# Three-bank rings in attention, carries on VectorE and a fifth GpSimd product in the scan stage

### What does this kernel compute?

```python
def step(h, inps):                      # scan, per token; D_INNER 128, D_STATE 16, forward and backward
    dt_t, B_t, C_t, u_t = inps
    dA = jnp.exp(dt_t[:, :, None] * A)
    h = dA * h + dt_t[:, :, None] * B_t[:, None, :] * u_t[:, :, None]
    y = jnp.einsum('bdn,bn->bd', h, C_t)
    return (h, y)
...
scores = jnp.einsum('bhtd,bhsd->bhts', q, k) / jnp.sqrt(jnp.float32(HD))   # 4 heads, 2 KV heads, HD 16
scores = jnp.where(causal[None, None], scores, jnp.float32(-1e+30))
att = jax.nn.softmax(scores, axis=-1)
y = jnp.einsum('bhts,bhsd->bhtd', att, v)
```

### Which lines change?

Scan stage: five states of a unit (2, 5, 8, 11, 14) get their product du*B from GpSimd, where four did (2, 6, 10, 14). The carry copies go from ScalarE to VectorE, each placed behind a product and ahead of the scan that waits for that product. The scan's wait on the carries is counted two units back. Attention: `ST` becomes three buffers of one bank, one for each head of a step, and the exponential of a step becomes two instructions of half the width, each releasing its own bank; `MX` becomes three banks. The semaphores count halves.

```diff
-    ON_POOL = (2, 6, 10, 14)
+    ON_POOL = (2, 5, 8, 11, 14)
...
                     load_c(w, 6)
+                    load_b(w, 4)
...
-                        if n >= 4 and u < U - 2:
-                            keep_carry(w, u, n - 4)
-                        if n < 4 and 0 < u < U - 1:
-                            keep_carry(w - 1, u - 1, S - 4 + n)
...
-                    if u > 0:
-                        dve.wait_ge(car_r, (carries(b, u, n - KB) if n >= KB else carries(b, u - 1, n + S - KB)) + CAR_0)
+                    if u > 1:
+                        dve.wait_ge(car_r, carries(b, u - 2, n) + CAR_0)
...
+                def keep_carry(w, u, n):
+                    if u < U - 2:
+                        dve.wait_ge(h_r, w * S + n + 1 + H_0)
+                        dve.tensor_copy(carry[u % 2][:, n:n + 1], hs[n % KB][:, N - 1:N]).then_inc(car_r, 1)
...
                             input_term(w, u, n)
+                            if n == 0 and u > 0:
+                                keep_carry(w - 1, u - 1, S - 1)
+                            if n > 1 and n - 1 in ON_POOL:
+                                keep_carry(w, u, n - 2)
+                            if n > 0:
+                                keep_carry(w, u, n - 1)
...
+    RING = 3
+    def ring(par, i, n):
+        return (par * n + i) % RING
+    def back(par, i, n):
+        wrapped = 2 * n % RING
+        return RING if par or i >= wrapped else wrapped
...
-        ST = [ctx.enter_context(nc.psum_tensor(f"at_ST{k}", [P, 2, 512], F32)) for k in range(2)]
-        MX = [ctx.enter_context(nc.psum_tensor(f"at_MX{k}", [P, 512], F32)) for k in range(2)]
+        ST = [ctx.enter_context(nc.psum_tensor(f"at_ST{k}", [P, 512], F32)) for k in range(RING)]
+        MX = [ctx.enter_context(nc.psum_tensor(f"at_MX{k}", [P, 512], F32)) for k in range(RING)]
...
-                    pe.wait_ge(mx_r, m + 1)
+                    k, d = ring(par, TOFF[j] + n, NTI), back(par, TOFF[j] + n, NTI)
+                    pe.wait_ge(mx_r, m - d + 1 + 3)
...
-                    if hh == 0:
-                        pe.wait_ge(e_r, g + 1)
-                    k2 = (SOFF[j] + e) % 2
+                    i = 2 * (SOFF[j] + e) + hh
+                    k, d = ring(par, i, 2 * NSI), back(par, i, 2 * NSI)
+                    pe.wait_ge(e_r, 2 * g + hh - d + 1 + 4)
+                    dst_bank = ST[k]
...
-                    if hh == 1:
-                        mm.then_inc(st_w, 1)
+                    mm.then_inc(st_w, 1)
...
-                    act.activation(E[(SOFF[j] + e) % 4][:, :, a:z], ST[(SOFF[j] + e) % 2][:, :, a:z], ACT.Exp,
-                                   scale=SC).then_inc(e_r, 1)
+                    for hh in range(2):
+                        act.wait_ge(st_w, 2 * g + hh + 1)
+                        act.activation(E[(SOFF[j] + e) % 4][:, hh, a:z], ST[ring(par, 2 * (SOFF[j] + e) + hh, 2 * NSI)][:, a:z], ACT.Exp,
+                                       scale=SC).then_inc(e_r, 1)
```

More of the change, by code:

```diff
@@ L516, in mamba_phase @@
         H_0, HC_0, Y_0, STEP_0, YZ_0, O_0, OUT_0, CAR_0, K_0 = 8, 8, 8, 2 * S, 4, 2, 4, 2 * S, 4
-        B_0, P_0 = NDVE, 4
+        B_0, P_0 = NDVE, 8
         ZH = (N + 1) // 2
@@ L528, in carries @@
         def carries(b, u, n):
-            if u >= Q * 2 - 2:
-                return (b * (U - 2) + (U - 2)) * S
-            return b * (U - 2) * S + (u * S + n + 1)
+            return b * (U - 2) * S + u * S + n + 1
         wl = 0
@@ L868, in decay @@
                                    scale=a_neg[k][:, n:n + 1]).then_inc(dA_r, 1)
-                def keep_carry(w, u, n):
-                    act.wait_ge(h_r, w * S + n + 1 + H_0)
-                    act.activation(carry[u % 2][:, n:n + 1], hs[n % KB][:, N - 1:N], ACT.Copy).then_inc(car_r, 1)
                 def unit(b, u, first, last):
@@ L1103, in attn_phase @@
     NTI = sum(NT)
-    assert NSI % 4 == 0 and NTI % 2 == 0
+    assert NSI % 4 == 0
+    RING = 3
[4 more added lines that the diff above has]
+        return RING if par or i >= wrapped else wrapped
     MTS = [n - 6 for n in NS]
@@ L1407, in tile @@
                     m = gb * NTI + (TOFF[j] + n)
-                    pe.wait_ge(mx_r, m + 1)
+                    k, d = ring(par, TOFF[j] + n, NTI), back(par, TOFF[j] + n, NTI)
+                    pe.wait_ge(mx_r, m - d + 1 + 3)
                     diag = 512 * c + w == P * (i + 1)
-                    k = (TOFF[j] + n) % 2
                     mm = pe.matmul(MX[k][:, 0:w], QS[par][0:96, h, i * P:i * P + P],
@@ L1428, in transposed @@
                         if off is None:
-                            dst, a, w = ST[k2][:, hh, n * P:n * P + P], 512 * j, P
+                            dst, a, w = dst_bank[:, n * P:n * P + P], 512 * j, P
                             diag, dd = k == NB - 1, n * P
                         else:
-                            dst, a, w = ST[k2][:, hh, off:512], 512 * j + off, 512 - off
+                            dst, a, w = dst_bank[:, off:512], 512 * j + off, 512 - off
                             diag, dd = k >= 4 * j, off
@@ L1436, in transposed @@
                         if diag:
-                            mm = pe.matmul(ST[k2][:, hh, dd:dd + P], identb[:], mask_k[:], start=False, stop=True)
-                    if hh == 1:
-                        mm.then_inc(st_w, 1)
+                            mm = pe.matmul(dst_bank[:, dd:dd + P], identb[:], mask_k[:], start=False, stop=True)
+                    mm.then_inc(st_w, 1)
                 def times_v(b, par, j, e):
                     s = b * NJ + j
-                    pe.wait_ge(e_r, b * NSI + (SOFF[j] + e + 2 + 2))
+                    pe.wait_ge(e_r, b * (2 * NSI) + 2 * (SOFF[j] + e + 2) + 4)
                     if e == 0:
@@ L1566, in first_max, with exponential @@
                     act.activation(m1[:, 0:W[t.j]], MI[0:NH, 0:W[t.j]], ACT.Copy).then_inc(mi_r, 1)
-                def exponential(b, j, e):
+                def exponential(b, par, j, e):
                     g = b * NSI + (SOFF[j] + e)
-                    act.wait_ge(st_w, g + 1)
                     act.wait_ge(pv_w, g + 1)
@@ L1587, in image @@
                             s = SOFF[j] + e
-                            exponential(b, j, e)
+                            exponential(b, par, j, e)
                             if e == MTS[j] + 1 and not (last and j == NJ - 1):
@@ L1622, in _ @@
             def _(dve):
-                for s_, n_ in ((n_pool, 9), (n_dve, 3), (r_pool, 3), (e_r, 2), (pv_w, 4), (mx_r, 2), (fin, 3), (o_r, 1), (y_r, 1),
+                for s_, n_ in ((n_pool, 9), (n_dve, 3), (r_pool, 3), (e_r, 4), (pv_w, 4), (mx_r, 3), (fin, 3), (o_r, 1), (y_r, 1),
                                (x2_out[0], 16), (x2_out[1], 16)):
@@ L1680, in tile @@
                     dve.wait_ge(mx_w, m + 1)
-                    dve.tensor_reduce(pm[:, i % 4, h, c:c + 1], MX[(TOFF[j] + n) % 2][:, 0:w], AX.X, ALU.max).then_inc(mx_r, 1)
+                    dve.tensor_reduce(pm[:, i % 4, h, c:c + 1], MX[ring(par, TOFF[j] + n, NTI)][:, 0:w], AX.X, ALU.max).then_inc(mx_r, 1)
                     if h == NH - 1 and c == i // 4:
-                        dve.wait_ge(mx_r, m + 1 + 2)
+                        dve.wait_ge(mx_r, m + 1 + 3)
                         dve.tensor_reduce(negm[par][:, i, :], pm[:, i % 4, :, 0:c + 1], AX.X, ALU.max,
```

### What does the profiler show before the change?

One profiled execution on the slowest core, in us unless ns is written; L12 is line 12 of the kernel. 1 busy time (PEld: TensorE's weight loads), 2 busy tenths in 40 slices (PEclk: granted clock), 3 DMA queues, 4 the chain that ended last, 5 costly groups with the idle time before them and its releaser, 6 DMA issues. The chain is left out here.

```text
span 7393.8 us, 108466 instructions
## 1 busy us (share of the span) xinstructions
PE 6511.3 (88%) x32797; PEld 2866.3 (39%) x32797; DVE 5640.0 (76%) x7505; ACT 4055.6 (55%) x5480; POOL 3118.5 (42%) x2209
## 2 busy tenths in 40 slices
PE   8878888888888888884898989898989998999999
PEld 3334444444444444442233333333333332333333
DVE  3339999999999999994878777777777784667676
ACT  4446666666666666661355545455555555445454
POOL 2118888888888888884101020201111100111111
PEclk9989999999999999996799999999999999999999
DMA  7515655555555556653010100001010100000000
GB/s 112 80 50 196 206 199 195 199 199 196 197 195 198 192 197 198 199 192 70 7 23 12 20 20 18 14 17 22 10 23 9 23 4 15 17 18 19 18 18 15
DMA packets 383757, 667.15 MB, mean 90 GB/s; under 512 B 251874, under 2 KB 261802, under 8 KB 382986
## 3 DMA queue, kind: packets, MB, share of 16 engines
q1 hardware_dynamic: 377162, 647.10, 29.1%
q0 software_dynamic: 3840, 12.85, 1.1%
q10 hardware_dynamic: 2176, 0.34, 0.0%
HBM read 591.41 MB, written 38.85 MB: 85 GB/s over the span
## 5 line engine op out<-in xcount | busy, mean ns | idle before, releaser
L1681 DVE TENSOR_REDUCE at_pm<-at_MX 128x1 f32<-128x512 f32 (+3 forms) x2912 | 1710.1, 625 | 458.3 <-PE at_MX L1411 342.5
L1574 ACT ACTIVATE at_E<-at_ST 128x1024 f32<-128x1024 f32 (+1 forms) x1472 | 1339.7, 923 | 1222.7 <-PE at_ST L1434 828.6
L1028 POOL TENSOR_TENSOR mb_hc<-mb_hs,mb_cs 128x785 f32<-128x785 f32 x1024 | 1746.0, 1714 | 393.2 <-DVE mb_hs L974 346.7
L735 PE MATMUL mb_PY<-mb_hc,mb_ident 128*128 128x512 f32 (+1 forms) x4096 | 1529.8, 510 | 0.0
L1411 PE MATMUL at_MX<-at_KS,at_QS 96*128 96x512 bf16 (+3 forms) x2912 | 1083.9, 376 | 195.1 <-DVE at_pm L1681 139.9
L974 DVE TENSOR_TENSOR_SCAN mb_hs<-mb_dA,mb_carry,mb_PB 128x785 f32<-128x785 f32 x576 | 1065.5, 1850 | 133.2 <-DVE mb_PB L958 97.1
L735 PEld LDWEIGHTS mb_PY<-mb_hc,mb_ident 128*128 128x128 f32 x4096 | 761.8, 197 | 630.6 <-issue 523.2
L1434 PE MATMUL at_ST<-at_QS,at_KS 98*128 98x512 bf16 (+3 forms) x3488 | 947.1, 332 | 39.7 <-DMA at_QS<-at_m 38.8
L958 DVE TENSOR_TENSOR mb_PB<-mb_du,mb_PB 128x785 f32<-128x785 f32 x768 | 738.2, 961 | 72.9 <-PE mb_PB L722 61.6
L1454 PE MATMUL at_PO<-at_E,at_V 128*32 128x512 f32 (+3 forms) x6976 | 723.2, 502 | 16.7 <-ACT at_O L1581 14.6
L1411 PEld LDWEIGHTS at_MX<-at_KS,at_QS 96*128 96x128 bf16 x2912 | 286.2, 99 | 1163.1 <-DVE at_pm L1681 979.4
(11 more groups left out here) (252 smaller groups left out, 8328.9 us busy)
## 6 DMA issues: line engine op xcount, KB each, us to landing
mb_cs<-scratch_bc_rows SPq DMA_DIRECT2D x512, 785.0 KB, 4.4
mb_bs<-scratch_bc_rows SPq DMA_DIRECT2D x256, 392.5 KB, 4.4
tok_img<-in_x_dram SPq DMA_DIRECT2D x16, 784.0 KB, 14.1
at_QS<-at_parts SPq DMA_DIRECT2D x192, 52.0 KB, 2.2
at_QS<-at_parts SPq DMA_DIRECT2D x192, 48.0 KB, 2.1
at_X<-scratch_h SPq DMA_DIRECT2D x8, 800.0 KB, 5.6
mo_x<-scratch_x SPq DMA_DIRECT2D x50, 128.0 KB, 2.4
mo_h<-scratch_h SPq DMA_DIRECT2D x50, 128.0 KB, 2.5
```

The costliest lines, as they stand in the source:

```text
L735: mm = pe.matmul(PY[:, lo:hi], ident[:], hc[n % KB][:, lo:hi], start=False, stop=n == S - 1, skip_group_check=True)
L1028: pool.tensor_tensor(hc[n % KB][:], hs[n % KB][:], cs[:, n % KB, :], ALU.mult).then_inc(hc_r, 1)
L1574: act.activation(E[(SOFF[j] + e) % 4][:, :, a:z], ST[(SOFF[j] + e) % 2][:, :, a:z], ACT.Exp, scale=SC).then_inc(e_r, 1)
L1681: dve.tensor_reduce(pm[:, i % 4, h, c:c + 1], MX[(TOFF[j] + n) % 2][:, 0:w], AX.X, ALU.max).then_inc(mx_r, 1)
```

### How fast was the old version?

| | |
|---|---|
| median time of three runs | 7414.97 us (7412.1 to 7416.42) |
| the profiled execution: its time, its span | 7395.69 us, 7393.8 us |
| busy over the span | PE 88%, DVE 76%, ACT 55%, POOL 42% |
| 520 to 3250 us (scan), 2730 us: busy | PE 2367.91, DVE 2479.37, ACT 1773.07, POOL 2324.76 us; granted clock 0.94 |
| 3560 to 6000 us (attention), 2440 us: busy | PE 2181.39, DVE 1855.39, ACT 1286.77, POOL 341.98 us; granted clock 0.96 |
| tiles of attention | 3513.0 to 6199.4 us |

### What happened to the run time?

Run time went down by 1.7%.

The changed kernel took 7283.19 us (median of four runs, 7266.62 to 7290.81) against 7413.53 us; the ratio is 0.9826, 95% interval 0.9803 to 0.9849. The profiled executions, 7393.8 us before and 7289.0 us after, divide like this.

| us | before | after | difference |
|---|---|---|---|
| up to the first scan | 563.0 | 565.1 | +2.1 |
| scan stage | 2804.5 | 2814.4 | +9.9 |
| between, with 97 tiles into `MX` ahead of the first step | 215.2 | 203.4 | -11.8 |
| attention | 2675.6 | 2562.9 | -112.7 |
| rest (experts) | 1135.5 | 1143.2 | +7.7 |

The account below looks back on a forecast made before the run. VectorE was taken to pace the scan stage, and TensorE and VectorE alternating over two MX banks attention. Taking 60 us off the scan stage and 80 off attention (110 less 30) gave 7,275 us, range 7,185 to 7,380.

Parts of the forecast that it names:

- The third bank saves 0.15 us for each of 736 pairs of steps, 110 us: Attention: a third MX bank removes most stalls of TensorE's weight load on VectorE, about 0.15 us per pair, 110 us.
- The lost bank of the step buffers and two half exponentials cost 30 us: Attention: ST with three banks for four, and exponentials split into two of 0.6 us, make TensorE stall; 30 us charged.
- The carry copies on VectorE are hidden in the gap between a product and its scan, at 15 us: Scan stage: 768 carry copies join VectorE, mostly hidden while a scan waits for its product; 15 us charged.
- One product moved to GpSimd saves 1.2 us a unit, and the scan stage falls by 60 us: Scan stage: VectorE saves 0.96 + 0.25 us a unit, 77 us over 64 units; with copies charged, 60 us off.
- GpSimd, at 40.4 us of a unit, is close but absorbed: Scan stage: GpSimd rises from 38.5 to 40.4 us of a unit of about 43; the eight-deep rings should absorb it.
- The other side, 7,503 us, by a binding step buffer: Attention: ST's ring binds, losing 0.35 us in each of 736 pairs, 258 us, for 7,503 us; slower was given 0.09.

### Why was the prediction right, and where it was wrong?

The forecast was 7,275 us, of which 80 us were to come off in attention and 60 in the scan stage. The kernel took 7283.19 us, ratio 0.9826. The total came out, its division did not: in the profiled executions attention and its lead-in fell by 124.5 us, and the scan stage grew by 9.9. One gain was forecast too small and the other did not come, so the mechanism in attention was right, and that the sum came so close is luck.

**The main cause is the third bank for the row-maximum tiles of attention.** With those tiles put back into two banks, and all else of the change kept, the kernel took 7429.56 us, 0.44% above the kernel before. Attention alone went from 2562.9 to 2694.6 us, and the lead-in, with 97 tiles ahead of the first step, from 203.4 to 218.1. TensorE and VectorE alternate over these banks. With two of them each waited more for the other: TensorE and its weight load for a free bank 1119.3 us before and 733.0 after, VectorE for a tile 441.9 and 351.2.

- *The third bank saves 0.15 us for each of 736 pairs of steps, 110 us.* Right in mechanism and nearly in size: 131.7 us, or 0.18 us a pair. The 0.15 us was an estimate from one stall of the trace. The term left out the tiles ahead of the first step, another 12 to 15 us.
- *The lost bank of the step buffers and two half exponentials cost 30 us.* Right in sign, and smaller: with two banks for the tiles and all else of the change, attention was 19.0 us longer than before, and some 12 us of that may belong to the fifth GpSimd product (below), which leaves 7 to 19. Half an exponential took 600 ns, as forecast. ScalarE did become a partner that TensorE waits for: TensorE and its weight load stood 150.4 us ahead of steps until it was done (424 times), after 32.2 (67 times).
- *The carry copies on VectorE are hidden in the gap between a product and its scan, at 15 us.* Better than that: with the copies as the only change of the scan stage, an odd unit took 42.43 us against 43.19.
- *One product moved to GpSimd saves 1.2 us a unit, and the scan stage falls by 60 us.* This step failed. The stage took 2814.4 us after 2804.5, and attention's half of the change by itself gave the same ratio, 0.9824. With the carry copies but the four old GpSimd states, the ratio was 0.9779, so it is the fifth product, at its new places, that lost the gain. The 1.2 us was worked out for VectorE alone; the prediction did not ask what the new places of the GpSimd states do to TensorE's order.
- *GpSimd, at 40.4 us of a unit, is close but absorbed.* Right: its instructions came to 40.1 us a unit (four groups of rows, 1363.4 us in 34 units), and with TensorE's clock kept up odd units ran in 41.48 us.
- *The other side, 7,503 us, by a binding step buffer,* did not come about; the price it needed, 0.35 us a pair, would be 258 us, and the 19.0 us measured are at most 0.03 a pair.

**What took the scan stage's gain.** TensorE spreads B into a row for each state whose product VectorE makes, and makes none for a GpSimd state. When state 5 became one, TensorE had almost nothing to do from the row of state 4 to that of state 6: it was idle 3.9 us of that time in the unit read, and the granted clock fell from 1.00 to 0.50. The D*x product (the skip term, four matmuls) stands behind the row of state 6 in its program, and that row waits for the scan of state 4. So the D*x product and one addition, at the low clock, took 2.82 and 2.44 us with VectorE's next row behind them, the row of state 7. VectorE waited: 4.39 us from scan 6 to scan 7 in odd units, for 2.96 before. That 1.4 us is the saving of the product, 1.2 us, and more.

The slow product is not new; its place is. The groups of its 512-column matmul, 1000 to 2500 us, before (969 ns each) and after (1056):

```profile
L728 PE MATMUL mb_PY<-mb_xc,mb_skip_diag 128*128 128x512 f32 x68 | 59.4, 969 | 29.1 <-DVE mb_yz L980 29.1
```

```profile
L726 PE MATMUL mb_PY<-mb_xc,mb_skip_diag 128*128 128x512 f32 x68 | 64.9, 1056 | 0.0
```

In odd units the whole product took 2.78 us before (at a granted clock of 0.50 to 0.52 in five of six units read) and 2.79 after, but it began 4.58 us ahead of scan 6 before, where state 6 needed no row, and 2.16 us ahead of it after.

Two runs show it, both with the second part of the split of B and C made earlier (see below). Filling TensorE's idle time with 28 matmuls that nobody needs, order and waits unchanged, brought the D*x matmul of 512 columns from 1058 to 592 ns, the step to 2.95 us and the stage from 2806.5 to 2735.7 us. Moving the D*x product ahead of the row of state 6 left that product slow (2.99 us in one unit, 2.74 on average in odd ones) but took the step to 2.95 us too, and the stage to 2742.8; with it the kernel took 7216.09 us, ratio 0.9745. So the late row needs both, the fallen clock and an order in which VectorE's next row stands behind the slow work; the kernel before had the first alone.

The Trainium skill, page "TensorE: Matmul & The Clock Gate", section "What's actually happening", knows two levels, 1.2 and 2.4 GHz; the trace agrees, with 1.00 and 0.50 granted and the same matmul at 592 ns when the clock was kept up and 1056 in the changed kernel.

**A theory that fell.** The wait that came up in the changed kernel's trace, 210.2 us of TensorE for the second part of the split of B and C, looked like the cause. With that part made earlier it fell to 57.6 us, TensorE's next wait rose by 163.6, and the stage moved by 8 us.

**What stays open.** At the rate of odd units (43.28 - 41.48 = 1.80 us) an undisturbed fifth product and the shorter gaps would give 115 us over 64 units; the stage showed at most 69 (2804.5 - 2735.7); the first steps of even units, where the output projection of an image quarter runs, and the wrap into the next image hold the rest, and no run took these apart. Nor does a run show why every kernel with five GpSimd products and three banks took 2559.6 to 2562.9 us in attention and 1143 to 1144 in the experts, where those with four took 2547.4 and 2550.4, and about 1135, in the same code. With the attention half alone, attention fell by 125.2 us, from 2675.6 to 2550.4.

### What carries over to other kernels?

When two engines hand tiles to each other and both wait now and then, a third buffer can pay even when it is taken from a ring with slack: 131.7 us for at most 19.0 here. When an engine is relieved of a product, look at what the engine that fed it does next, in order: here the D*x product, slow in both kernels (2.78 and 2.79 us), came to stand between two rows and made the second 1.4 us late for the engine that was to gain. A new wait in the trace is a suspect only; take it away alone and see whether the time moves or only the next wait grows.

### What was not expected of the hardware?

- A VectorE copy of one column between a product and the scan that waits for the product cost nothing and more: the scan started 1.14 us after the product's start with the copy and 1.24 without, in the pairs below. With the copies as the scan stage's only change, that distance averaged 1.21 us in the first eight states of odd units and 1.11 in the others, for 1.24 with attention alone changed, and the step from scan 7 to 8 was 2.85 us for 2.98. Why it shrinks is not shown. The first fence is from the timeline of the changed kernel, the second from that of the kernel before:

```profile
1504.94 0.96 DVE L948 TENSOR_TENSOR mb_PB<-mb_du,mb_PB 128x785 f32<-128x785 f32 x1
1505.81 0.15 DVE L970 COPY mb_carry<-mb_hs 128x1 f32<-128x1 f32 x1
1506.08 1.85 DVE L964 TENSOR_TENSOR_SCAN mb_hs<-mb_dA,mb_carry,mb_PB 128x785 f32<-128x785 f32 x1
```

```profile
1502.00 0.96 DVE L958 TENSOR_TENSOR mb_PB<-mb_du,mb_PB 128x785 f32<-128x785 f32 x1
1503.24 1.85 DVE L974 TENSOR_TENSOR_SCAN mb_hs<-mb_dA,mb_carry,mb_PB 128x785 f32<-128x785 f32 x1 [0.28 <-DVE mb_PB L958]
```

- Work that is not needed can shorten a stage: 28 extra matmuls in each unit but one took 70.8 us off it, with the order and the waits of the rest unchanged and the granted clock up from 0.93 to 0.98 over 560 to 3370 us.
